# A ring of four for the edge weights in SBUF, and GpSimd waiting at every third quad

### What is the reference?

```python
hid = silu(edge_scalars @ fc_w1 * _inv(64))          # 400000 x 64
w = hid @ fc_w2 * _inv(64)                           # 400000 x 224
w1, w2, w3, w4, w5 = split(w, [64, 128, 160, 192])
es, ev = h_s[edge_src], h_v[edge_src]                # the gathered rows
m_s1 = w1 * es * e0
m_s2 = w4 * einsum('eci,ei->ec', ev, e1) * _inv(3)
m_v1 = (w2 * es)[:, :, None] * e1[:, None, :]
m_v2 = w3[:, :, None] * ev * e0[:, :, None]
m_v3 = w5[:, :, None] * cross(ev, e1[:, None, :]) * _inv(2)
agg_s = segment_sum(concat([m_s1, m_s2]), edge_dst) * inv_nn
agg_v = segment_sum(concat([m_v1, m_v2, m_v3]), edge_dst) * inv_nn
# linear maps, gates, x + result, layer norm
```

### Which lines change?

The weights no longer stay in PSUM until VectorE has multiplied them: ScalarE copies each quad's 128 x 4 x 224 weights from `psw` to a ring of four in SBUF (`wsb`), and VectorE reads them there. TensorE makes the weights two quads ahead in place of one, and the hidden layer one pair further ahead, into two places (`hid`). On VectorE `prod`, `sel` and `shifts` get four places in place of two, so it waits for the sums of quad q - 4 in place of q - 2. GpSimd waits before the first gather of each third quad in place of each second, for the same state (quads up to q - 3 summed). The number and size of the gathers, matmuls, products and stores stay the same. (A branch for inputs that this data doesn't take is left out of the diff.)

```diff
--- before.py
+++ after.py
@@ -34,7 +34,10 @@
 RING = 8
 ROUNDS = QUADS // RING
 REST = QUADS - ROUNDS * RING
-GROUP = 2
+GROUP = 3
+WRING = 4
+PRING = 4
+SRING = 4
 QE = QT * P
 CH = QE // 2
 E4_ROUNDS = 12
@@ -428,14 +431,15 @@
             return ctx.enter_context(nc.semaphore(name))
 
         es, es_loaded = m.es, m.es_loaded
-        hid = sb("hid", [P, 2 * CH])
+        hid = sb("hid", [P, 2, 2 * CH])
+        wsb = sb("wsb", [P, WRING, QT, WN])
         idx = sb("idx", [P, 1], I32)
         rows = sb("rows", [P, RING * QT, F])
-        prod = sb("prod", [P, 2, QT, PW])
+        prod = sb("prod", [P, PRING, QT, PW])
         hot = sb("hot", [P, 2, 2 * QT, W8])
-        sel = sb("sel", [P, 2, QT, K4, W8])
+        sel = sb("sel", [P, PRING, QT, K4, W8])
         tsum = sb("tsum", [P, 2, PW])
-        shifts = sb("shifts", [P, 2, 2, K4, W])
+        shifts = sb("shifts", [P, SRING, 2, K4, W])
         aggsb = sb("aggsb", [P, 2, AW])
 
         ag = sb("nag", [P, K4 * AW])
...
@@ -700,10 +705,17 @@
 
                 act.wait_ge(hid_summed, r + 1)
                 if free:
-                    act.wait_ge(w_ready, 2 * r)
-                nc.scalar.activation(hid[:], psx[:], ACT.Silu, scale=HID ** -0.5).then_inc(hid_ready, 1)
+                    act.wait_ge(w_ready, 2 * (r - 1))
+                nc.scalar.activation(hid[:, r % 2, :], psx[:], ACT.Silu, scale=HID ** -0.5).then_inc(hid_ready, 1)
                 if following:
                     load(r + 1)
+
+            def copy_weights(q):
+
+                act.wait_ge(w_ready, q + 1)
+                if q >= WRING:
+                    act.wait_ge(prod_ready, q - WRING + 1)
+                nc.scalar.activation(wsb[:, q % WRING, :, :], psw[q % 2][:, :, 0:WN], ACT.Copy).then_inc(w_copied, 1)
 
             def copy_out(q, i, b, free):
                 act.wait_ge(quad_summed, q + 1)
@@ -762,8 +774,10 @@
                 rest = quads < RING
                 for u in range(quads):
                     i, b = R * (RING // 2) + u // 2, u % 2
-                    if b == 0 and not (rest and u == quads - 2):
-                        activate(i + 1, True, not (rest and u == quads - 4))
+                    if not (rest and u >= quads - 2):
+                        copy_weights(R * RING + u + 2)
+                    if b == 0 and not (rest and u >= quads - 4):
+                        activate(i + 2, True, not (rest and u == quads - 6))
                     if gating and u == 1:
                         node_gates(R - 3, P, main)
                     if turning and u == (3 if rest else 5):
@@ -786,6 +800,9 @@
 
             with act.If(miss == 0):
                 activate(0, False, True)
+                copy_weights(0)
+                copy_weights(1)
+                activate(1, False, True)
                 round_of(0, RING, True, False, False)
                 round_of(1, RING, False, False, False, True)
                 round_of(2, RING, False, True, False)
...
@@ -838,30 +855,30 @@
                     hot[:, u // 2 % 2, :, :], m.win[:, 0:W8].unsqueeze(1).to_broadcast([P, 2 * QT, W8]),
                     m.local[:, tiles].unsqueeze(2).to_broadcast([P, 2 * QT, W8]), ALU.is_equal).then_inc(hot_ready, 1)
 
-            def products(I, u, first, tiles=QT):
+            def products(I, u, tiles=QT):
 
                 q = I * RING + u
                 b = u % 2
-                if not first:
-                    dve.wait_ge(tiles_summed, q - 1)
+                if q >= PRING:
+                    dve.wait_ge(tiles_summed, q - PRING + 1)
                 if b == 0:
                     window_hits(I, u)
                 if b == 0:
                     dve.wait_ge(hot_ready, RING // 2 * I + u // 2 + 1)
                 nc.vector.tensor_tensor(
-                    sel[:, b, :, :, :], hot[:, u // 2 % 2, QT * b:QT * b + QT, :].unsqueeze(2).to_broadcast([P, QT, K4, W8]),
+                    sel[:, q % PRING, :, :, :], hot[:, u // 2 % 2, QT * b:QT * b + QT, :].unsqueeze(2).to_broadcast([P, QT, K4, W8]),
                     m.e4[:, ds(q * QT, QT), :].unsqueeze(3).to_broadcast([P, QT, K4, W8]), ALU.mult)
                 if tiles < QT:
                     nc.vector.memset(rows[:, QT * u + tiles:QT * u + QT, :], 0.0).then_inc(pad_cleared, 1)
                     dve.wait_ge(pad_cleared, 1)
-                dve.wait_ge(w_ready, q + 1)
+                dve.wait_ge(w_copied, q + 1)
                 dve.wait_ge(rows_loaded[u], 16 * (QT * I + tiles))
                 vec = rows[:, QT * u:QT * u + QT, :]
-                all_products(prod[:, b, :, :], psw[b], vec, QT).then_inc(prod_ready, 1)
-                if not first:
-                    dve.wait_ge(quad_summed, q - 1)
+                all_products(prod[:, q % PRING, :, :], wsb[:, q % WRING, :, :], vec, QT).then_inc(prod_ready, 1)
+                if q >= SRING:
+                    dve.wait_ge(quad_summed, q - SRING + 1)
                 nc.vector.tensor_tensor(
-                    shifts[:, b, :, :, :].rearrange("p h k n -> p h (k n)"),
+                    shifts[:, q % SRING, :, :, :].rearrange("p h k n -> p h (k n)"),
                     m.shift[:].rearrange("p k n -> p (k n)").unsqueeze(1).to_broadcast([P, 2, P]),
                     m.off[:, ds(q, 1), :].rearrange("p o h -> p (o h)").unsqueeze(2).to_broadcast([P, 2, P]),
                     ALU.is_equal).then_inc(shifts_ready, 1)
@@ -916,7 +933,7 @@
 
             def round_of(R, quads, first, finishing, stored):
                 for u in range(quads):
-                    products(R, u, first and u < 2, LAST_REAL if quads < RING and u == quads - 1 else QT)
+                    products(R, u, LAST_REAL if quads < RING and u == quads - 1 else QT)
                     if finishing and u == 2:
                         node_residual(R - 3, P, main, stored)
                     if finishing and u == 3:
@@ -997,19 +1014,22 @@
 
             def weights(r, b):
 
+                q = 2 * r + b
+                if q >= 2:
+                    pe.wait_ge(w_copied, q - 1)
                 if b == 0:
                     pe.wait_ge(hid_ready, r + 1)
                 for c in range(2):
                     both = psw[b][:, 2 * c:2 * c + 2, :].rearrange("p t w -> p (t w)")
                     at = CH * b + P * c
-                    ins = nc.tensor.matmul(both[:, 0:256 + WN], hid[:, at:at + P], m.fc2[:], start=True, stop=True)
+                    ins = nc.tensor.matmul(both[:, 0:256 + WN], hid[:, r % 2, at:at + P], m.fc2[:], start=True, stop=True)
                 ins.then_inc(w_ready, 1)
 
             def sum_tiles(q, b):
 
                 pe.wait_ge(prod_ready, q + 1)
                 for j in range(QT):
-                    ins = nc.tensor.matmul(pst[b][W * j:W * j + W, 0:PW], sel[:, b, j, :, :], prod[:, b, j, :],
+                    ins = nc.tensor.matmul(pst[b][W * j:W * j + W, 0:PW], sel[:, q % PRING, j, :, :], prod[:, q % PRING, j, :],
                                            start=True, stop=True, tile_position=(0, W * j))
                 ins.then_inc(tiles_summed, 1)
 
@@ -1017,9 +1037,9 @@
 
                 pe.wait_ge(tsum_copied, q + 1)
                 pe.wait_ge(shifts_ready, q + 1)
-                ins = nc.tensor.matmul(psg[:, 0:PW], shifts[:, b, 0, :, :], tsum[:, b, :], start=True, stop=not before)
+                ins = nc.tensor.matmul(psg[:, 0:PW], shifts[:, q % SRING, 0, :, :], tsum[:, b, :], start=True, stop=not before)
                 if before:
-                    ins = nc.tensor.matmul(psg[:, 0:PW], shifts[:, b, 1, :, :], tsum[:, 1 - b, :], start=False, stop=True)
+                    ins = nc.tensor.matmul(psg[:, 0:PW], shifts[:, q % SRING, 1, :, :], tsum[:, 1 - b, :], start=False, stop=True)
                 ins.then_inc(quad_summed, 1)
 
             def node_turn(k, width, bufs, c, landed):
@@ -1048,14 +1068,16 @@
                 rest = quads < RING
                 for u in range(quads):
                     q, i, b = R * RING + u, R * (RING // 2) + u // 2, u % 2
-                    if not (rest and u == quads - 1):
-                        weights(i + b, 1 - b)
-                    if b == 0 and not (rest and u == quads - 2):
+                    if not (rest and u >= quads - 2):
+                        weights(i + 1, b)
+                    if b == 0 and not (rest and u >= quads - 4):
                         if gating and u in (0, 2):
                             pe.wait_ge(n_freed, 3 * R - (6 if u else 7))
                         if turning and u == 6:
                             pe.wait_ge(n_freed, 3 * R - 5)
-                        hidden(i + 1)
+                        hidden(i + 2)
+                    if b == 1 and (gating and u == 1 or turning and u >= 5):
+                        pe.wait_ge(hid_ready, min(i + 3, QUADS // 2))
                     if gating and u == 1:
                         node_lin(R - 3, P, main)
                     if turning and u == (3 if rest else 5):
@@ -1073,6 +1095,8 @@
```

(7 more changed lines are left out.)

### What does the profiler show before the change?

How to read it: one execution, slowest core, us unless ns; L and a number is a source line. 1 busy time by engine, 2 the same in 40 slices (tenths; PEclk the granted TensorE clock), 3 DMA queues, 4 the chain that set the end, 5 groups by cost and what they waited for, 6 DMA issues and landing times.

```text
span 4813.3 us, 58263 instructions
## 1 busy us (share of the span) xinstructions
PE 4224.7 (88%) x15455; PEld 1695.5 (35%) x15455; DVE 2503.9 (52%) x7621; ACT 2010.0 (42%) x5178; POOL 2968.2 (62%) x3136
## 2 busy tenths in 40 slices
PE   8888888888888898888888888888888888888887
PEld 6233333333333333333333333333333333333333
DVE  4555555555555555555555555555555555555554
ACT  3344444444444444444444444444444444444443
POOL 1666666666666666666666666666666666666664
PEclk9999999999999999999999999999999999999998
DMA  6433333333333434343343333343434343333332
GB/s 199 142 101 104 102 104 101 104 101 104 101 104 102 105 102 107 102 104 104 102 105 102 104 101 105 101 105 103 106 101 105 102 105 101 105 101 104 101 104 81
DMA packets 395275, 510.13 MB, mean 106 GB/s; under 512 B 71267, under 2 KB 277808, under 8 KB 394580
## 3 DMA queue, kind: packets, MB, share of 16 engines
q0 software_dynamic: 150000, 256.20, 22.5%
q10 hardware_dynamic: 175802, 180.62, 12.0%
q1 hardware_dynamic: 69162, 69.75, 5.3%
HBM read 426.23 MB, written 80.06 MB: 105 GB/s over the span
## 4 chain that ended last, share of the span: by engine, by line
another core or an unknown queue 38%; ACT 23%; PE 14%; issue 12%; ACTq 11%; DMA 0%; SPq 0%; DVE 0%; DVEq 0%
ACT aggsb L714 15%; ACTq L733 8%; PE psg L1020 5%; PE psg L1022 4%; ACT tsum L738 2%; ACTq L721 2%; PE psw L1005 2%; ACT hid L704 2%; PE pst_e L1012 2%; ACT L759 1%; PE psx L1035 1%; ACT L704 1%; ACT vec_s L755 1%; PE psx L1044 0%
## 5 line engine op out<-in xcount | busy, mean ns | idle before, releaser
L665 POOL DMA_INDIRECT rows<-h_table,src_cols x3125 | 2966.7, 949 | 1799.9 <-issue 936.0
L532 DVE TENSOR_TENSOR prod<-psw,rows 128x384 f32<-128x384 f32 (+2 forms) x3128 | 1208.7, 448 | 743.5 <-PE psw L1005 433.3
L1005 PE MATMUL psw<-fc,hid 128*128 128x480 f32 x3128 | 1473.6, 594 | 0.7 <-ACT hid L704 0.7
L714 ACT ACTIVATE aggsb<-psg 32x160 f32<-32x160 f32 x3128 | 920.5, 294 | 1252.9 <-remote 952.2
L1020 PE MATMUL psg<-tsum,shifts 128*128 128x448 f32 x1564 | 779.9, 581 | 499.8 <-ACT tsum L738 497.8
L1005 PEld LDWEIGHTS psw<-fc,hid 128*128 128x128 f32 x3128 | 533.1, 190 | 930.2 <-issue 873.1
L863 DVE TENSOR_TENSOR shifts<-shift,tile_offset 128x256 f32<-128x256 f32 x782 | 332.5, 425 | 948.3 <-remote 619.3
L1012 PE MATMUL pst_e<-prod,sel 128*32 128x448 f32 x6256 | 774.0, 567 | 2.4 <-DVE prod L543 1.8
L1022 PE MATMUL psg<-tsum,shifts 128*128 128x448 f32 x1562 | 752.8, 565 | 0.0
L1020 PEld LDWEIGHTS psg<-tsum,shifts 128*128 128x128 f32 x1564 | 245.7, 191 | 889.4 <-ACT tsum L738 813.7
L996 PE MATMUL psx<-es,fc 128*128 128x512 f32 x782 | 413.9, 611 | 58.7 <-issue 32.1
(11 more groups left out here) (142 smaller groups left out, 1523.8 us busy)
## 6 DMA issues: line engine op xcount, KB each, us to landing
es<-in_esP ACTq DMA_DIRECT2D x391, 256.0 KB
agg_table<-aggsb ACTq DMA_DIRECT2D x782, 80.0 KB
rows<-h_table,src_cols POOLq DMA_INDIRECT x3125
nag<-agg_table SPq DMA_DIRECT2D x96, 320.0 KB
h_table<-hrow ACTq DMA_DIRECT2D x24, 320.0 KB, 3.2
nxr<-in_x SPq DMA_DIRECT2D x96, 80.0 KB
out<-yn SPq DMA_DIRECT2D x95, 80.0 KB
xa<-in_xT SPq DMA_DIRECT2D x24, 256.0 KB, 2.6
```

The source lines that it names most:

```text
L532: return nc.vector.tensor_tensor(out, w_part, ev, ALU.mult)
L665: nc.gpsimd.indirect_dma_start(out=rows[:, u * QT + j, :], out_offset=None, in_=m.h, in_offset=bass.IndirectOffsetOnAxis(ap=m.src[:, t:t + ...
L714: ins = nc.scalar.activation(aggsb[r, b, :], picked(psg[r, :], k), ACT.Copy)
L1005: ins = nc.tensor.matmul(both[:, 0:256 + WN], hid[:, at:at + P], m.fc2[:], start=True, stop=True)
```

### What were the times without the change?

| | |
|---|---|
| time, median of 3 runs | 4818.03 us (4816.49 to 4821.58) |
| the profiled execution's own time | 4815.51 us |
| its span in the trace | 4813.3 us |
| granted TensorE clock, mean | 0.979 of full speed |
| TensorE busy | 4224.7 us, 88% |
| VectorE busy | 2503.9 us, 52% |
| ScalarE busy | 2010.0 us, 42% |
| GpSimd busy | 2968.2 us, 62% |
| DMA queue of the gathers | 150000 packets, 256.20 MB |

### Faster or slower?

The edit cost 27.2% of the run time.

The kernel became 27% slower: 6126.13 us in the median of 8 runs (6112.99 to 6155.59) against 4818.43 us before (8 runs). The ratio is 1.2723, with a 95% interval of 1.2697 to 1.2749. (Ratios with an interval are of means over the fast runs without the profiled one, so they differ a little from the quotient of the medians.) The profiled execution took 6101.53 us, with a span of 6099.4 us.

A forecast was written before the change was run, and what follows sets the result against it. Two nearly equal chains, TensorE and GpSimd with its waits, were taken to bound the loop. Dropping 130 waits saves 250 us (4568 us) or 196 us (4622 us); predicted between, nearer the second: 4605 us, range 4540 to 4715 us.

The forecast's parts named there:

- The wait of GpSimd taken as a fixed cost of 1.92 us: On GpSimd, each wait for sums costs 1.92 us beyond the ordinary gap; 130 fewer save 250 us, giving 4568 us.
- TensorE held up for 1.5 us a wait as before: On TensorE, each GpSimd wait still causes 1.5 us idle; 130 fewer save only 196 us, giving 4622 us.
- TensorE's busy time left as it was: On TensorE, busy 4224.7 of 4813.3 us, so even without a gap the loop cannot shrink below about 88%.
- The added copy of 0.92 us: On ScalarE, copying 128 x 896 weights a quad takes an estimated 0.92 us, standing where TensorE runs ahead of it.
- Fewer waits are longer ones: Rival on GpSimd: waits are lack of progress, and ScalarE's copy adds 240 us, giving 5058 us; slower had 6%.

### Why was the prediction wrong, and what set the time?

**The main cause.** While GpSimd issues gathers in an unbroken row, TensorE's semaphore updates arrive late from about the fifth gather on. A third of the late ones still come during the row; the others come in a burst 1.9 us (before) or 2.0 us (after) past its last gather. With rows of 8 gathers, as in the kernel before, the update of the combination (the step that adds a quad's sums to those of the quad before) is late by about 3.5 us once in two quads, and TensorE is idle for 1.5 us a pair of quads (588.6 us over 391 pairs, 497.8 of them waiting for ScalarE's copy of a sum). The change makes the rows 12 long. The delays are then up to 8 us and more, TensorE runs out of work (it does the next combination only when ScalarE has copied the sum, and ScalarE doesn't hear of the sum), and its clock falls as well. The kernel before with nothing changed but the wait at each third quad took 6123 us; the whole change took 6126 us. Conversely, an added wait of GpSimd for its own gathers, after the sixth of twelve, brought the changed kernel to 5166 us.

**The wait of GpSimd taken as a fixed cost of 1.92 us, so that a third fewer waits would save 196 to 250 us: this is the step that failed.** The times were read rightly and explained wrongly. The wait did begin at 3003.97 us, after the sum had ended at 3003.22 us, and did last till 3006.19 us. But the trace records an update of the sums at 3005.93 us, as one of four in a burst from 3005.84 us. GpSimd waited for an update that had been held while its own row of gathers ran and that came through only in the pause. Hence the pause was no overhead to be saved but the time in which the other engines got their signals. In the changed kernel 259 waits lasted 7.34 us each, 1900 us together, where 389 had lasted 2.22 us each, 864 us together. The trace of the kernel before also showed that something was held elsewhere. ScalarE and VectorE were both released at 3005.86 us, by a combination that had ended at 3002.33 us:

```profile
3001.79 0.54 PE L1022 MATMUL psg<-tsum,shifts 128*128 128x448 f32 x1
...
3005.86 1.22 ACT L714 ACTIVATE aggsb<-psg 32x160 f32<-32x160 f32 x4 [5.91 <-remote]
3005.86 0.42 DVE L863 TENSOR_TENSOR shifts<-shift,tile_offset 128x256 f32<-128x256 f32 x1 [1.52 <-remote]
```

ScalarE waited 952.2 us in this way over the whole kernel before, in 267 waits. A fixed cost of GpSimd does not delay those two.

**TensorE held up for 1.5 us a wait as before, so that its idle time falls with the number of waits: wrong in the same way.** TensorE's idle time went from 588.6 to 1432.0 us. What each row costs TensorE grew with the row, from 1.5 us a pair to 5.5 us for three quads (1432.0 / 260).

**TensorE's busy time left as it was (the sum took off idle time alone): a term that was left out.** It went from 4224.7 to 4667.4 us for the same matmuls. After 7 us of idleness two matmuls took 1.86 us, where they had taken 0.92 us, and the mean granted clock was 0.865 in place of 0.979. Of the 1286 us that the span grew by, these are 443 us.

**The added copy of 0.92 us, put where TensorE runs ahead: right in size (0.915 us), but something beside it was left out.** With the rings a gather takes 1019 ns in place of 949, 217 us in all. The traces show which gathers became longer: in the changed kernel the 1283 that run at the same time as a product of VectorE take 1123 ns, the other 1842 take 946 ns. Before the change, with the weights read from PSUM, the two kinds took 951 and 948 ns. So the whole growth lies beside products that read both inputs from SBUF. When GpSimd waited at each second quad as before, the whole change otherwise kept took 5056 us, 1.0395 times the kernel before (1.0328 to 1.0463). There the gathers were 219 us longer and the span 239 us. With rows of 12 that cost did not show (6123 us without the rings, 6126 us with them): GpSimd waited 2120 us for the sums without the rings and 1900 us with them, so the longer gathers took the place of waiting. No run put the weights back into PSUM alone, so the step from the place of the weights to the longer gathers is read from the traces and not shown by a run.

**Fewer waits are longer ones: this way to the other side, named with a slower end at 5058 us, came true, but as lack of signals and not of progress.** The 240 us named for it came from the copy falling between combination and tile copy, and that was not it: without the copy the loss was the same.

**What stays open.** Where TensorE's updates are held. The ends of matmuls in this trace are modelled, and so the runs do not tell a signal that waits from matmuls whose writes are confirmed late. The Trainium skill, in "Perfetto Trace Analysis", section "Tensor Engine Instruction (MATMUL, LD_WEIGHTS)", states that the end in the profile is computed, and that the update is pushed only once PSUM has acknowledged all bytes; the delays seen here, 8.7 us in the stretch shown, lie somewhere behind that computed end. Nor is it settled what makes the holding begin. After a pause until the gathers had landed (2.17 us) most updates were still prompt in the seventh gather (0.68) and few in the eighth (0.22), which may point to gathers not yet done piling up and not to a count; no run tests this.

### What carries over to other kernels?

Where "remote" ends waits on several engines at the same instant, look up when the awaited update was made: if its maker had long been done, find the engine whose pause comes with the burst. Here an unbroken row of more than four or so gathers on GpSimd kept TensorE's signals back. Such rows should be broken by pauses that really stop GpSimd, and taking out a wait that others benefit from is not a saving, however needless it looks on its own engine. How often to pause is a balance: none of the kernels here with other pauses was faster than the one before with its rows of 8 (4852.7 us with a wait at every quad, 5166 and 5271 us for the changed kernel with one and two pauses more in twelve gathers).

### What did the runs show of the hardware that was not expected?

- During an unbroken row of indirect gathers TensorE's semaphore updates were prompt (under 0.3 us) in the first four gathers, 580 of 584 before and 692 of 692 after the change (779 of 822 with the added pause after the sixth). In the sixth few were (2 of 185 and 39 of 186), and from the seventh on almost none (9 of 673 and 10 of 1061). From the sixth to the ninth gather the median delays were 1.3 to 8 us in all three kernels with rows of 12. Over 99% of the updates of ScalarE and VectorE came within 0.3 us all the while, so the holding concerned TensorE alone.
- The updates that were held beyond the row's end mostly came together, 0.06 to 0.09 us apart, 1.9 to 2.5 us after its last gather (median; 1.9 in the kernel before, 2.0 in the changed one, 2.5 in the kernel before with rows of 12). A gather's record is over after 0.95 us, and GpSimd's waits for its last gathers to land took 2.17 us more. The Trainium skill, "Perfetto Trace Analysis", section "DMA Instruction — SWDGE (GPSIMD)", says that such a record ends when the descriptors are written and not when the data has moved; by that the pause agrees.
- A wait that is already met is no pause. With a wait at every quad, GpSimd ran through every second one in most places (336 rows of 8), and the time was 4852.7 us against 4839.59 us.
- Gathers took 7% longer (1019 in place of 949 ns) in the kernel with the weights in SBUF and the deeper rings, and all of it fell on those beside a product of VectorE (1123 against 946 ns).
